# A causal attention block with two of eight experts: one course of 32 attention units and one of 32 expert steps

**Profiler page.** How to read it: one execution, slowest core, us unless ns; L and a number is a source line. 1 busy time by engine, 2 the same in 40 slices (tenths; PEclk the granted TensorE clock), 3 DMA queues, 4 the chain that set the end, 5 groups by cost and what they waited for, 6 DMA issues and landing times. The chain is left out here.

```text
span 6043.0 us, 116717 instructions
## 1 busy us (share of the span) xinstructions
PE 5056.1 (84%) x47039; PEld 3296.6 (55%) x47299; DVE 2937.1 (49%) x9864; ACT 2132.9 (35%) x4169; POOL 581.6 (10%) x1312
## 2 busy tenths in 40 slices
PE   4489999999999984988888889898689887887784
PEld 3266666666666653555455545554456554655553
DVE  6534444444444442677667767766322332334333
ACT  2232222222222221566566656665222222222121
POOL 2300000000000013111111111111000000000000
PEclk7699889989989986999999999999789888888885
DMA  0100000000000012000000000000000001000000
GB/s 23 30 8 2 2 2 2 2 2 2 2 2 2 2 37 60 9 4 9 4 8 4 9 4 8 4 8 1 36 1 1 1 1 39 1 1 1 1 1 8
DMA packets 33024, 51.25 MB, mean 8 GB/s; under 512 B 8445, under 2 KB 23959, under 8 KB 31842
## 3 DMA queue, kind: packets, MB, share of 16 engines
q1 hardware_dynamic: 29154, 39.66, 2.1%
q10 hardware_dynamic: 2304, 2.11, 0.1%
q0 software_dynamic: 1024, 1.78, 0.1%
HBM read 39.02 MB, written 4.19 MB: 7 GB/s over the span
## 5 line engine op out<-in xcount | busy, mean ns | idle before, releaser
L1157 PE MATMUL psum<-g_still,ident_bf 128*128 128x512 bf16 (+6 forms) x3128 | 943.8, 349 | 75.5 <-issue 73.5
L2277 DVE TENSOR_REDUCE l_m<-psum 128x2 bf16<-128x512 f32 x768 | 503.7, 692 | 167.9 <-PE psum L1881 164.9
L1157 PEld LDWEIGHTS psum<-g_still,ident_bf 128*128 128x128 bf16 x3388 | 409.2, 139 | 143.4 <-issue 83.7
L2153 ACT ACTIVATE l_probs<-psum,l_mcol 128x1024 f32<-128x1024 f32 x384 | 406.3, 1109 | 177.3 <-PE psum L1919 177.3
L1881 PE MATMUL psum<-l_kb,l_qmb 32*128 32x256 bf16 x1536 | 299.6, 277 | 71.1 <-DVE l_m L2277 52.2
L1237 ACT ACTIVATE g_th<-g_pre 128x256 f32<-128x256 f32 x512 | 191.5, 417 | 349.9 <-DVE g_pre L1270 349.9
L1919 PE MATMUL psum<-l_qm,l_keys 32*128 32x256 f32 x3072 | 269.6, 424 | 14.5 <-issue 14.5
L1270 DVE TENSOR_TENSOR g_pre<-g_encp,psum 128x256 f32<-128x256 f32 x512 | 192.8, 418 | 168.8 <-PE psum L1188 122.0
L1945 PE MATMUL psum<-l_probs,l_v 128*32 128x256 f32 x3072 | 224.2, 413 | 46.2 <-DVE l_o L2317 28.7
L2164 ACT COPY l_heads_out<-psum 128x256 f32<-128x256 f32 (+1 forms) x292 | 130.0, 445 | 370.3 <-PE psum L1945 187.0
L2277 DVE TENSOR_REDUCE l_cm<-psum 128x4 bf16<-128x256 f32 x400 | 166.2, 427 | 178.3 <-PE psum L1881 178.2
(11 more groups left out here) (569 smaller groups left out, 10723.5 us busy)
## 6 DMA issues: line engine op xcount, KB each, us to landing
s_w<-in_S_w SPq DMA_DIRECT2D x16, 256.0 KB, 5.2
f_w<-in_F_w SPq DMA_DIRECT2D x2, 2048.0 KB
l_wf<-in_L_W SPq DMA_DIRECT2D x7, 576.0 KB, 3.8
l_w<-in_L_W SPq DMA_DIRECT2D x1, 3072.0 KB, 10.1
l_wc<-in_L_W SPq DMA_DIRECT2D x7, 384.0 KB, 2.9
l_nw<-in_L_nw SPq DMA_DIRECT2D x1, 2304.0 KB, 7.9
l_wa<-in_L_W SPq DMA_DIRECT2D x7, 320.0 KB, 2.8
h_w<-in_H_W ACTq DMA_DIRECT2D x16, 129.0 KB, 3.0
```

Of the source, the lines that this page charges most:

```text
L1157: pe.matmul(psum[:, bank, 0:cols], cst["ident_bf"][:], still[:, 0:cols], start=True, stop=True)
L2153: act.activation(probs[:, u % 2, chunk, :].rearrange("p (g n) -> p g n", g=GROUP), psum[:, 0:GROUP, S * chunk:S * chunk + S], ACT.Exp, bia ...
L2277: dve.tensor_reduce(place, psum[:, c.bank(("max", u, g)), 0:x.tiles * x.width] .rearrange("p (t k) -> p t k", t=x.tiles), AX.X, ALU.min)\
```

**Starting point.**

| what | value |
|---|---|
| median of three runs | 6051.03 us (6046.5 to 6054.4) |
| profiled execution, its own time | 6044.81 us |
| its span | 6043.0 us |
| TensorE matmuls busy, of the span | 5056.1 us (84%) |
| VectorE busy | 2937.1 us (49%) |
| ScalarE busy | 2132.9 us (35%) |
| the last add into the tokens in `top2_block`, first and last pair | 4502.8 and 5066.1 us |

**Computes.**

```python
def _L2_ffn_ref(x, w_qkv, w_o, g1, b1, wg, w1, bb1, w2, bb2, g2, b2):
    B, S, D, H, E, K, F = (1, 128, 128, 16, 8, 2, 512)
    b, s, d = x.shape                      # 8, 256, 128
    hd = d // H                            # 8
    q, k, v = jnp.split(x @ w_qkv, 3, axis=-1)
    to_heads = lambda t: t.reshape(b, s, H, hd).transpose(0, 2, 1, 3)
    q, k, v = (to_heads(q), to_heads(k), to_heads(v))
    scores = jnp.einsum('bhqd,bhkd->bhqk', q, k) / jnp.sqrt(jnp.float32(hd))
    scores = jnp.where(causal, scores, jnp.finfo(scores.dtype).min)
    attn = jax.nn.softmax(scores, axis=-1)
    o = jnp.einsum('bhqk,bhkd->bhqd', attn, v)
    o = o.transpose(0, 2, 1, 3).reshape(b, s, d) @ w_o
    h = layernorm(x + o, g1, b1)
    probs = jax.nn.softmax(h @ wg, axis=-1)
    topv, topi = jax.lax.top_k(probs, K)
    topv = topv / topv.sum(-1, keepdims=True)
    w = (topv[..., None] * jax.nn.one_hot(topi, E, dtype=h.dtype)).sum(-2)
    h1 = jax.nn.gelu(jnp.einsum('bsd,edf->ebsf', h, w1) + bb1[:, None, None, :])
    y = jnp.einsum('ebsf,efd->ebsd', h1, w2) + bb2[:, None, None, :]
    moe = jnp.einsum('ebsd,bse->bsd', y, w)
    return layernorm(h + moe, g2, b2)
...
    x = x + _L2_ffn_ref(_layernorm(x, axis=-1), ...)
```

**Change tried.** The four iterations become one stretch of engine code with no loop. Each head group of 32 rows now has a row group of TensorE of its own: four products with 32 rows each take the place of four with 128. The row maxima are computed with a sign turned and with the causal mask laid down first over the whole row; they are turned and written into a spare row of the queries, with a row of ones in the keys. The masked half of the key scores, and of the exponentials and values, is left out. The 32 units are one course, with the projections of the neighbouring pairs between them. All 16 tiles are routed at once after the attention. The 32 expert steps are one course, and the bias of the results is one product of the routing weights with the eight bias rows, once per pair. The expert weights load last, with a semaphore of their own.

```diff
 F_DH = 8
+F_UNITS = 2 * GROUP
+F_VALUES, F_MAXIMA, F_SHARED = 4, 5, 7
...
+        count, steps_count = F_UNITS * PAIRS, PAIRS * E
...
+        def unit(u):
+            n, k = divmod(u, F_UNITS)
+            return n, k // GROUP, k % GROUP
...
-                                 (b1, "F2_b1"), (b2, "F2_b2"), (causal32, "c_causal"), (causalT32, "c_causalT")):
+                for dst, src in ((causal32, "c_causal"), (causalT32, "c_causalT"), (wqkv, "F2_wqkv"), (wo, "F2_wo"),
+                                 (wg, "F2_wg"), (b1, "F2_b1"), (narrow, "c_narrow")):
...
+                    sp.dma_start(dst[:], dram[src]).then_inc(sig["experts"], 16)
+            @block.tensor
+            def _(pe):
...
+                def spare_bank(use):
+                    at = order[use]
+                    if at >= 2:
+                        kind, u, g = uses[at - 2]
+                        if kind == "max":
+                            pe.wait_ge(sig["row_max_ready"], GROUP * u + g + 1)
+                        else:
+                            pe.wait_ge(sig["queries_ready"], u + 1)
+                    return F_MAXIMA + at % 2
+                def max_scores(u, g):
+                    if u >= count:
+                        return
+                    n, b, j = unit(u)
+                    if g == 0 and b == 0:
+                        pe.wait_ge(sig["bf_queries_ready"], GROUP * n + j + 1)
+                        pe.wait_ge(sig["bf_keys_ready"], n + 1)
+                    bank = spare_bank(("max", u, g))
+                    pe.matmul(psum[:, bank, :], cst["neg_ident"][:], causal[:], start=True, stop=False)
+                    for t in range(2):
+                        cols = P * (t + 1)
+                        last = pe.matmul(psum[:, bank, S * t:S * t + cols], qmb[group(g), n % 2, j, S * b + P * t:S * b + P * t + P],
+                                         kb[group(g), n % 2, S * b:S * b + cols], start=False, stop=t == 1)
+                    last.then_inc(sig["max_scores_ready"], 1)
+                def turn_max(u):
+                    if u >= count:
+                        return
+                    pe.wait_ge(sig["row_max_ready"], GROUP * (u + 1))
+                    bank = spare_bank(("turn", u, 0))
+                    for t in range(2):
+                        last = pe.matmul(psum[:, bank, P * t:P * t + P], m[:, u % GROUP, t, :], cst["ident_bf"][:],
+                                         start=True, stop=True)
+                    last.then_inc(sig["max_turned"], 1)
+                def scores(u, c):
+                    n, b, j = unit(u)
+                    if c == 0:
+                        pe.wait_ge(sig["queries_ready"], u + 1)
+                        if b == 0:
+                            pe.wait_ge(sig["keys_ready"], 2 * n + min(j + 1, 2))
+                        if u:
+                            pe.wait_ge(sig["probs_ready"], 2 * u)
+                    for g in range(GROUP):
+                        pe.matmul(psum[:, g, S * c + P * c:S * c + S], keys[group(g), n % 2, j % 2, S * b + P * c:S * b + P * c + P],
+                                  qm[group(g), u % 2, P * c:S], start=True, stop=False)
+                    for g in range(GROUP):
+                        at = S * c + P * c
+                        last = pe.matmul(psum[:, g, at:at + P], cst["ident_bf"][:], causalT[:, c, P * c:P * c + P],
+                                         start=False, stop=True)
+                    if c == 1:
+                        last.then_inc(sig["scores_ready"], 1)
+                def values(u):
+                    if not 0 <= u < count:
+                        return
+                    n, b, j = unit(u)
+                    pe.wait_ge(sig["probs_ready"], 2 * u + 2)
+                    pe.wait_ge(sig["v_taken"], n + 1)
+                    if u:
+                        pe.wait_ge(sig["values_taken"], u)
+                    for c in range(2):
+                        for g in range(GROUP):
+                            last = pe.matmul(psum[group(g), F_VALUES, P * c:S], v[:, n % 2, 2 * b + c, GROUP * g + j, :],
+                                             probs[:, u % 2, c, g, P * c:S], start=c == 0, stop=c == 1)
+                    last.then_inc(sig["values_ready"], 1)
+                def turn_values(u):
+                    if not 0 <= u < count:
+                        return
+                    pe.wait_ge(sig["values_copied"], u + 1)
+                    for t in range(2):
+                        last = pe.transpose(psum[:, F_VALUES, P * t:P * t + P], heads_out[:, u % 2, P * t:P * t + P], cst["ident"][:])
+                    last.then_inc(sig["values_turned"], 1)
...
+                for u in range(count):
+                    p, k = divmod(u, F_UNITS)
+                    values(u - 1)
+                    scores(u, 0)
+                    max_scores(u + 1, 2)
+                    scores(u, 1)
+                    max_scores(u + 1, 3)
+                    max_scores(u + 2, 0)
+                    chain(p, k)
+                    turn_values(u - 1)
+                    turn_max(u + 1)
+                    max_scores(u + 2, 1)
+                values(count - 1)
+                turn_values(count - 1)
+                turn_o(PAIRS - 1)
+                project_o(PAIRS - 1)
...
+                def units(s):
+                    if s >= steps_count:
+                        return
+                    p, e = divmod(s, E)
+                    pe.wait_ge(sig["hT_ready"], p + 1)
+                    for i in range(EF):
+                        if s >= 1:
+                            pe.wait_ge(sig["gelu_ready"], EF * (s - 1) + i + 1)
+                        pe.matmul(psum[:, i, :], w1[:, e, i, :], hT[:, p, :], start=True, stop=True)\
+                            .then_inc(sig["units_ready"], 1)
+                def result(s):
+                    p, e = divmod(s, E)
+                    pe.wait_ge(sig["gelu_ready"], EF * (s + 1))
+                    if s >= 2:
+                        pe.wait_ge(sig["expert_added"], s - 1)
+                    elif s == 1:
+                        pe.wait_ge(sig["logits_taken"], 1)
+                    for t in range(PT):
+                        for i in range(EF):
+                            last = pe.matmul(psum[:, 4 + s % 2, P * t:P * t + P], hid[:, s % 2, i, P * t:P * t + P],
+                                             w2[:, e, i, :], start=i == 0, stop=i == EF - 1)
+                    last.then_inc(sig["expert_ready"], 1)
...
+                for s in range(steps_count):
+                    p, e = divmod(s, E)
+                    units(s + 1)
+                    result(s)
+                    if e == 4:
+                        pe.wait_ge(sig["weights_ready"], 1)
+                        if p:
+                            pe.wait_ge(sig["wT_ready"], p)
+                        for t in range(PT):
+                            last = pe.transpose(psum[0:E, 6, P * t:P * t + P], w_a[:, PT * p + t, :], cst["ident"][:])
+                        last.then_inc(sig["w_turned"], 1)
+                    if e == 5:
+                        pe.wait_ge(sig["wT_ready"], p + 1)
+                        if p:
+                            pe.wait_ge(sig["bias_added"], p)
+                        for t in range(PT):
+                            last = pe.matmul(psum[:, 7, P * t:P * t + P], wT[:, P * t:P * t + P], b2[:], start=True, stop=True)
+                        last.then_inc(sig["bias_ready"], 1)
...
+            @block.scalar
+            def _(act):
+                def exponentials(u, c):
+                    if c == 0:
+                        act.wait_ge(sig["scores_ready"], u + 1)
+                        if u >= 2:
+                            act.wait_ge(sig["values_ready"], u - 1)
+                    act.activation(probs[:, u % 2, c, :, P * c:S], psum[:, 0:GROUP, S * c + P * c:S * c + S], ACT.Exp,
+                                   scale=F_DH ** -0.5).then_inc(sig["probs_ready"], 1)
+                def copy_values(u):
+                    if not 0 <= u < count:
+                        return
+                    act.wait_ge(sig["values_ready"], u + 1)
+                    if u >= 2:
+                        act.wait_ge(sig["values_turned"], u - 1)
+                    act.copy(heads_out[:, u % 2, :], psum[:, F_VALUES, 0:S]).then_inc(sig["values_copied"], 1)
...
+                for u in range(count):
+                    p, k = divmod(u, F_UNITS)
+                    copy_values(u - 1)
+                    exponentials(u, 0)
+                    exponentials(u, 1)
+                    chain(p, k)
+                copy_values(count - 1)
...
-        with nc.Fori(0, PAIRS) as pair:
-            def x(t):
-                return X[:, ds(pair * PT + t, 1), :].rearrange("p a d -> p (a d)")
...
-            def own_max(u, h):
-                b, g = u // 4, u % 4
-                return [(slice(256 * t, 256 * t + 256),
```

(204 more changed lines are left out.)

372 lines of the change are left out of this document (195 added, 177 removed).

**Estimate beforehand.** TensorE was taken as the bound; attention 192, experts 250 and edges 51 us sum to 493 instead of 756 us, 263 less. With 8 us from expert weights, 271 come off: 5780 us, range 5735 to 5825.

**Outcome.** Change in run time: -4.7%.

| what | before | after |
|---|---|---|
| median, us | 6048.76 (4 runs, 6037.25 to 6054.4) | 5760.88 (4 runs, 5735.71 to 5791.72) |
| ratio after to before | | 0.9529, 95% interval 0.948 to 0.9577 |
| profiled execution, us; its span, us | 6044.81; 6043.0 | 5762.91; 5761.1 |
| the changed phase, first weight load issued to end of the last add into the tokens, us | 769.6 | 499.9 |

The kernel is 288 us faster by the medians. In the two profiled executions the spans differ by 281.9 us, and 269.7 us of these lie in the phase itself. The other 12 us lie in the phase behind it, which is the same code.

What follows compares the result with a forecast made beforehand.

Steps and rivals of the forecast that it cites:

- the bound of attention and experts: Attention and experts: TensorE bounds them, busy 72.31 of 75 us and 72.23 of 73 us in a pair.
- the two stretches of 19 and 22 us per pair: Chains of single steps in each pair, besides attention and experts: their 41 us are paid once and not four times.
- 32 units of 6.0 us: Attention: units cost as in the phase before, so 192 us where four stretches of 75 us were 300.
- the bias product as 0.41 us per tile: Experts: it holds TensorE that long, 13 us per pair, so 73 us become 60.
- 250 us for all experts: Experts: four pairs cost 240 us; the bias by routing weights and its transposes give back some 10 us.
- the new bias by routing weights: Experts: this bias and its transposes should give back some 10 us in all, an estimate.
- the expert weights that are no longer waited for: Before the first unit: no longer waiting for these weights should give some 8 us more.
- 271 us off in all: Whole phase: 263 us less from 493 us instead of 756, plus some 8 us from the expert weights.
- the edges: Single-step chains: 41 us paid once, plus an estimated 10 us for routing 16 tiles in one chain; 51 us.
- The strongest way to slower: Attention and experts: serial score-bank loop, lower clock, 12 us units, doubled expert steps; 384 and 500 us, 6230 us; slower 0.02.

**Why the prediction was right, with two terms mis-sized.**

The main cause: TensorE has less to do in this phase, and stands still less. Its busy time there fell from 644.63 to 453.19 us, and its time without work from 125 to 48 us; the phase fell from 769.6 to 499.9 us. About 190 of the 288 us come from four parts, because a kernel with these four put back took 5950.81 us. One by one, their worth was (the figures by trace hold the attention against 203.1 us, which the same attention code took without a long stretch at the lower clock, in the kernel whose experts alone were set back):

- The bias of the expert results as one product per pair: with a product per tile and expert put back alone, the kernel took 72.5 us longer, 69.5 us by the trace of its experts.
- The attention as one course over all pairs: cut at the pairs, the kernel took 76.4 us longer, 57 us by the trace of its attention.
- Four head groups on four row groups of TensorE: with score and maximum products over all 128 rows (its scores are then sums over four heads) it took 52.9 us longer, 40 us by the trace.
- The masked half left out: computed again, it cost 26.6 us, 21 us by the trace.

By the medians these four come to 228 us, by the traces to 188 us; the four together, put back in one kernel, lengthened the phase by 185 us. What is left, 84 us of the phase, was not taken apart by a run. The stages of the kernel with the four parts back show where it lies: its stretches of single steps (the head, the boundaries between pairs, the routing, the tail) take 98 us, where those before took some 177 us; its attention takes 17 us less, with the maxima written into the queries instead of subtracted by products; and its experts take 11 us more. So most of the rest comes from single steps done once for all pairs or hidden behind the experts, and little from the maxima. Which of these steps is worth how much is not shown.

The prediction, point by point:

- It took TensorE as the bound of attention and experts, and the two stretches of 19 and 22 us per pair as chains of single steps paid once instead of four times. The runs bear this out. Head, the step between and the tail now take 21, 24 and 7 us, together 52 us. The forecast had 51 us for them from four equal pairs of 189 us. The phase before was 14 us longer than these four pairs, because of its first head, and 8 us of that were forecast to go, so that 57 us is the number to hold the 52 us against.
- It took the attention as 32 units of 6.0 us, 192 us, from the units of the phase before. It measured 216.1 us. This is the first term that was mis-sized, and 13 us of the 24 are the clock: in the profiled execution it stood at 0.50 from 4485 to 4515 us with TensorE busy for all 30 of them, and units took 8.61 us there that took 5.32 us in a kernel with the same attention code and without such a stretch. That kernel's attention took 203.1 us. Its units took 6.1 us on average, the first two of them 6.86 and 8.65 us at the lower clock, so the unit was sized well (4 us in all); the other 7 us lie ahead of the first unit and behind the last, for which the term had nothing.
- It took the bias product as 0.41 us per tile, read from the start of its weight load to the start of the next load, hence 13 us per pair, and 250 us for all experts. The saving was put too low; this is the second term that was mis-sized. An expert's step fell from 9.44 to 7.01 us (the distance of VectorE's adds in the two traces), 2.43 us or 0.61 us per tile, because the eight products between two bias products were slower as well. The experts took 232 us.
- It sized the new bias by routing weights at some 10 us in all. Two expert steps of a pair, with the turned weights and with the new product, took 7.44 and 8.29 us in place of 7.01, so 1.7 us per pair and about 7 in all.
- It gave 8 us to the expert weights that are no longer waited for. From the first load's issue to the first maximum product it took 31.6 us before and 21.2 after, so 10 us. No run put that wait back alone, so its share of the 10 us is not shown.
- It took 271 us off in all, and the phase lost 269.7 us (769.6 to 499.9). That it was so close is luck: the attention's 24 us too little, the experts' 18 us too much and the edges' 5 us too much nearly cancelled.
- The strongest way to slower, one serial loop per unit and a clock at its lower level for the whole phase, did not come: the mean clock stayed at 0.89.

The predicted 5780 us lie 19 us above the median of 5760.88 us. Of the 282 us between the two profiled spans, 13 us come from the unchanged phase behind, where the same products were granted 0.82 in place of 0.80; in the traces of other kernels with most of the change in them that phase took 959 to 977 us, so this part is chance.

**What to carry to other kernels.**

Measure what a small product costs from one repetition of the whole group to the next, with and without it, and not from its own gap: here a product with one row cost half as much again as the gap showed. Where four products use 32 rows each, operands that start at different row groups run nearly three times as fast with the same instructions. Stitching iterations into one course pays twice, for the chains of single steps at the boundaries and for the clock that falls in them: with the course cut at the pairs, the clock was 0.50 to 0.70 in the boundaries and still about 0.80 over the units of every pair.

**What the runs showed that was not expected.**

TensorE's granted clock fell to its lower level (1.2 of 2.4 GHz) after it had stood still for 2.3 us, in a course that is otherwise 90% busy. This happened at all six such waits in three traces (the changed kernel, the one with the bias product put back, the one with the masked half computed). Five times the clock was back four to six us after the work went on. In the changed kernel's second wait it stayed low for 38 us, although TensorE was then busy without a break (30.00 of 30.00 us at 0.50). Neither that kernel's first wait nor the same code in the kernel with the bias product back did so, and the five units in the stretch took 13.0 us longer for it: single profiles of this phase differ by that much for this reason alone. With the normalisation of the attention output, which made these waits, spread over three units, the waits were gone, and the clock still fell once, for three us behind a wait of 0.97 us. What held it down for 38 us stays open.
